# Seam row inside the last chunk of hop 0, and one operand of hop 1's large products in PSUM

### What is the reference?

```python
def _agg(ent, rel, head, tail, etype, fc_w, fc_b):
    a_input = jnp.concatenate([ent[head], ent[tail]], axis=-1)
    e_input = jnp.sum((a_input @ fc_w.T + fc_b) * rel[etype], axis=-1)
    e = jax.nn.leaky_relu(e_input, negative_slope=0.2)
    m = jax.ops.segment_max(e, head, num_segments=n)
    exp_e = jnp.exp(e - m[head])
    denom = jax.ops.segment_sum(exp_e, head, num_segments=n)
    alpha = exp_e / denom[head]
    return jax.ops.segment_sum(ent[tail] * alpha[:, None], head, num_segments=n) + ent
for _ in range(2):
    ent = _agg(ent, relation_emb, head, tail, edge_type, fc_w, fc_b)
    ent = ent / jnp.maximum(jnp.linalg.norm(ent, axis=-1, keepdims=True), 1e-12)
out = _layernorm(x + ent)
```

### Which lines change?

Two things change. In the last chunk of hop 0 the small operations of the seam's row stand between those of the chunk (`seam_max`, `seam_first`, `seam_weights`, `seam_turned`, `seam_sum`, `seam_row_0`, `seam_root`, `seam_norm`); the lookup of group 2 and the 20 scans follow it, and three seam gathers follow the first 14 tail gathers of hop 1. In hop 1 `held...` tiles in PSUM take the place of SBUF tiles for one operand of each large product or sum of two tensors (`typ`, `ex`, `decay`, `rd`, `rs`, `mean`, the capture mask, the heads' projections and the intermediate `held` of `finish`). The bodies cut from `seam_weights` and `seam_sum` are the lines of the old code after the loop. ScalarE's part follows it: it writes `held_ex` and `held_decay` in hop 1, and squares and roots the seam's row in the last chunk of hop 0.

```diff
-            for n in range(3):
+            for n in range(2):
                 look(n, psX)
                 project(NCN + n, (NCN + n) % 2)
 
...
                 pe.wait_ge(s_mat, 3 + 3 * h + 3)
                 te.matmul(psR[0][:, 0:CO], sxT[:, :], S[:, :, K], start=True, stop=True).then_inc(s_bc, 1)
                 if h == 0:
+                    project(NCH - 1, 1)
                     pe.wait_ge(s_v, NCH + 1)
                     pe.sem_inc(s_turn_pe, 1)
                     transposes(lambda k: rowO[:, 0, k, 0:C], 1, P, C, s_tr)
                     pe.wait_ge(s_trc, NCH + 1)
                     pe.wait_ge(s_pre, NCN + 1 + NCH)
                     products(1, P, C, s_pr)
+
+                    look(2, psM)
...
             pool.wait_ge(s_sw, 16)
-            for n, of, to, done in ((2, rows1, last_row, s_lr), (3, rows1, seam_row, s_sg), (3, head_xs, seam_x, s_sg)):
-                pool.indirect_dma_start(
-                    out=to, out_offset=None, in_=of,
-                    in_offset=bass.IndirectOffsetOnAxis(ap=seam_i[:, n:n + 1].bitcast(U32), axis=0)).then_inc(done, 16)
-
-
             def tails(j, b):
                 pool.wait_ge(s_idx, NCH + j + 1)
                 pool.sem_inc(s_turn, 1)
...
                     ).then_inc(s_wr[b], 16)
 
             tails(0, 0)
+            for n, of, to, done in ((2, rows1, last_row, s_lr), (3, rows1, seam_row, s_sg), (3, head_xs, seam_x, s_sg)):
+                pool.indirect_dma_start(
+                    out=to, out_offset=None, in_=of,
+                    in_offset=bass.IndirectOffsetOnAxis(ap=seam_i[:, n:n + 1].bitcast(U32), axis=0)).then_inc(done, 16)
+
             tails(1, 1)
...
+        flatT = psT[:, :, :].rearrange("p n x -> p (n x)")
+        held = flatT[:, 0:K * C].rearrange("p (k c) -> p k c", c=C)
+        held_A = flatT[:, 0:K * R].rearrange("p (k r) -> p k r", r=R)
+        held_typ = flatT[:, K * R:2 * K * R].rearrange("p (k r) -> p k r", r=R)
+        held_part = flatT[:, 1024 - CO - 1:1024]
+        small = flatT[:, 1024:1536]
+        held_end, small = small[:, 0:T], small[:, T:]
+        held_rd, held_rs, held_mean, held_iota, held_first, held_last = (
+            small[:, a:a + n] for a, n in ((0, K), (K, K), (2 * K, K), (3 * K, R), (3 * K + R, R), (3 * K + 2 * R, R)))
+        held_ex = psP[:, 1, 512 - 2 * K:512].rearrange("p (n k) -> p n k", n=2)
+        held_decay = psP[:, :, :].rearrange("p n x -> p (n x)")[:, 0:CO * (K + 1)].rearrange("p (c k) -> p c k", k=K + 1)
...
+            def seam_max():
+
+                ve.tensor_scalar(dg[:, 0, :], ident[:, :], mL, None, ALU.mult).then_inc(s_mat, 1)
+
+            def seam_first(fe):
+                link(ve.tensor_tensor(capm[:, :], mb[:, 1:K + 1], fe, ALU.mult))
+                link(ve.tensor_reduce(sv[:, 10:11], capm[:, :], AX.X, ALU.add))
+                link(ve.tensor_tensor(sv[:, 10:11], sv[:, 10:11], mF, ALU.add))
+
+            def seam_weights(h, mF_):
...
+            def seam_turned(h):
+                dve.wait_ge(s_bc, 6 + 3 * h + 2)
+                ve.tensor_copy(sxT[:, :], psM[:, P:2 * P]).then_inc(s_mat, 1)
+
+            def seam_sum(h, x0, rd_):
...
+            def seam_row_0():
+
+                link(ve.tensor_scalar(seam_v[:, :], first[:, 0:C], sv[:, 13:14], None, ALU.mult))
+                ve.tensor_tensor(seam_v[:, :], seam_v[:, :], seam_row[:, 0:C], ALU.add).then_inc(s_srow, 1)
+
+            def seam_root():
+                dve.wait_ge(s_ssq, 1)
+                ve.tensor_reduce(sv[:, 11:12], seam_sq[:, :], AX.X, ALU.add).then_inc(s_sask, 1)
+
+            def seam_norm():
+                dve.wait_ge(s_srt, 1)
+                link(ve.tensor_scalar(sv[:, 12:13], sv[:, 12:13], 1e-12, None, ALU.max))
+                link(ve.reciprocal(sv[:, 12:13], sv[:, 12:13]))
+                dve.wait_ge(s_dump[0], 16 * NP2)
+                ve.tensor_scalar(rowO[:, 0, 0, 0:C], seam_v[:, :], sv[:, 12:13], None, ALU.mult).then_inc(s_v, 1)
...
+                    iota_, end_, rd_ = ((kept_iota, kept_end, kept_rd) if kept else (iota_r, first_end, rd) if h == 0 else
+                                        (held_iota, held_end, held_rd))
+                    typ_, ex_, decay_, part_ = (typ, ex, decay, part) if h == 0 else (held_typ, held_ex, held_decay, held_part)
+                    link(ve.tensor_tensor(typ_[:, :, :], iota_[:, :].unsqueeze(1).to_broadcast([P, K, R]),
                                           wide(type_f[:, cc], K, R), ALU.is_equal))
                     if h == 0:
...
-                        fa, la = (cap[:, n * R:(n + 1) * R, :].rearrange("p r k -> p k r") for n in range(2))
-                        last_A = last_row[:, A0:A0 + R]
-                        link(ve.tensor_tensor(fa, first_A.unsqueeze(1).to_broadcast([P, K, R]), wide(in_first[:, cc], K, R), ALU.mult))
-                        link(ve.tensor_tensor(la, last_A.unsqueeze(1).to_broadcast([P, K, R]), wide(in_last[:, cc], K, R), ALU.mult))
+                        fa, la = held_A, cap[:, 0:R, :].rearrange("p r k -> p k r")
+                        link(ve.tensor_tensor(fa, held_first.unsqueeze(1).to_broadcast([P, K, R]), wide(in_first[:, cc], K, R), ALU.mult))
+                        if static and b == 0:
+                            dve.wait_ge(s_lr, 16)
+                            ve.tensor_copy(held_last, last_row[:, A0:A0 + R]).then_inc(s_lrc, 1)
+                            dve.wait_ge(s_lrc, 1)
+                        link(ve.tensor_tensor(la, held_last.unsqueeze(1).to_broadcast([P, K, R]), wide(in_last[:, cc], K, R), ALU.mult))
                         link(ve.tensor_tensor(fa, fa, la, ALU.add))
                         link(ve.tensor_tensor(fa, fa, AE[:, :, cc].rearrange("p r k -> p k r"), ALU.add))
...
+                    if seam:
+                        seam_max()
+                        seam_first(first_end[:, cc])
                     if nodes:
                         node_centre(j, b, i, kept)
                     link(ve.tensor_copy(XI[:, :, 0], S[:, :, K]))
                     dve.wait_ge(s_ex, x0 + j + 1)
                     link(ve.tensor_tensor(XI[:, :, 1:K + 1], Tl[:, :, 0:CO].rearrange("p k c -> p c k"),
-                                          ex[:, 1:2, :].to_broadcast([P, CO, K]), ALU.mult))
-                    link(ve.tensor_tensor_scan(S[:, :, :].rearrange("p c k -> p (c k)"), decay[:, :, :].rearrange("p c k -> p (c k)"),
+                                          ex_[:, 1:2, :].to_broadcast([P, CO, K]), ALU.mult))
+                    if seam:
+                        seam_weights(h, sv[:, 10:11])
+                    link(ve.tensor_tensor_scan(S[:, :, :].rearrange("p c k -> p (c k)"), decay_[:, :, :].rearrange("p c k -> p (c k)"),
                                                XI[:, :, :].rearrange("p c k -> p (c k)"), 0.0, ALU.mult, ALU.add))
...
+                        if seam:
+                            seam_turned(h)
                         if h == 0 and not static:
                             keep_A(j - 2, b)
                         fe = end_[:, cc]
                         link(ve.tensor_tensor(cap[:, :, :], SM[:, :, 1:K + 1], fe.unsqueeze(1).to_broadcast([P, CO + 1, K]), ALU.mult))
-                        link(ve.tensor_reduce(part[:, :], cap[:, :, :], AX.X, ALU.add))
-                        link(ve.tensor_tensor(first[:, :], first[:, :], part[:, :], ALU.add))
+                        link(ve.tensor_reduce(part_[:, :], cap[:, :, :], AX.X, ALU.add))
+                        link(ve.tensor_tensor(first[:, :], first[:, :], part_[:, :], ALU.add))
                         if nodes:
                             node_squares(j)
                         if taking and h == 1:
                             take_rows(taking[0], psM[:, 0:K])
                         if look:
                             choose(look[0], range(2))
+                        if seam:
+                            seam_sum(h, x0, sv[:, 13:14])
+                            seam_row_0()
 
                     def rest():
+                        if seam:
+                            seam_norm()
...
-                rd_, rs_ = (kept_rd, kept_rs) if kept else (rd, rs)
-                link(ve.tensor_tensor(vv, agg, wide(rd_[:, 0:K0], K0), ALU.mult))
-                ve.tensor_tensor(vv, vv, rowsH[:, :, 0:C], ALU.add).then_inc(s_sq, 1)
+                rd_, rs_ = (kept_rd, kept_rs) if kept else (rd, rs) if h == 0 else (held_rd, held_rs)
+                via, mean_ = (vv, mean) if h == 0 else (held[:, 0:K0, :], held_mean)
+                link(ve.tensor_tensor(via, agg, wide(rd_[:, 0:K0], K0), ALU.mult))
+                ve.tensor_tensor(vv, via, rowsH[:, :, 0:C], ALU.add).then_inc(s_sq, 1)
                 if h == 0:
                     free()
                 meanwhile[0]()
-                finish_norm(K0, root + 1, rs_)
+                finish_norm(K0, root + 1, rs_, between)
...
-                    link(ve.tensor_tensor(vv, vv, wide(rs[:, 0:K0], K0), ALU.mult))
```

(176 more changed lines are left out.)

### What did one profiled run look like?

How to read it: one execution, slowest core, us unless ns; L and a number is a source line. 1 busy time by engine, 2 the same in 40 slices (tenths; PEclk the granted TensorE clock), 3 DMA queues, 4 the chain that set the end, 5 groups by cost and what they waited for, 6 DMA issues and landing times. The chain is left out here.

```text
span 2619.0 us, 20561 instructions
## 1 busy us (share of the span) xinstructions
PE 986.8 (38%) x3413; PEld 613.2 (23%) x3413; DVE 1849.9 (71%) x3725; ACT 868.5 (33%) x1592; POOL 1752.1 (67%) x1607
## 2 busy tenths in 40 slices
PE   5466123333333333333244354353434434343300
PEld 5355111111111111111133233232322223232200
DVE  8999856765765665676766788676776767677663
ACT  3233046655655655665322111111111111111111
POOL 1000276777777777777772777777777777777776
PEclk9955555555555555555565566566566566666555
DMA  5355234454445445445341422122222212222110
GB/s 141 86 140 150 66 88 122 111 143 133 113 129 140 117 121 145 119 112 142 95 125 65 133 88 92 56 91 63 84 79 69 93 56 91 60 86 65 41 46 13
DMA packets 92081, 255.90 MB, mean 98 GB/s; under 512 B 32117, under 2 KB 39318, under 8 KB 92042
## 3 DMA queue, kind: packets, MB, share of 16 engines
q1 hardware_dynamic: 39859, 183.42, 22.9%
q0 software_dynamic: 50368, 71.78, 11.7%
q10 hardware_dynamic: 1815, 0.27, 0.1%
HBM read 157.80 MB, written 102.23 MB: 99 GB/s over the span
## 5 line engine op out<-in xcount | busy, mean ns | idle before, releaser
L588 POOL DMA_INDIRECT area<-rows,gi x1176 | 1279.7, 1088 | 416.9 <-issue 389.4
L636 POOL DMA_INDIRECT out<-area,place x392 | 457.9, 1168 | 119.4 <-issue 119.4
L787 PE MATMUL psR<-area,row_t 128*98 128x512 f16 (+1 forms) x896 | 302.7, 505 | 488.4 <-DVE area L1242 432.4
L770 PE MATMUL psR<-area 128*128 128x392 f16 x392 | 198.8, 507 | 289.7 <-ACT area L915 249.5
L787 PEld LDWEIGHTS psR<-area,row_t 128*98 128x98 f16 x896 | 143.0, 175 | 643.0 <-DVE area L1242 445.4
L956 ACT ACTIVATE area<-area 128x896 f32<-128x896 f32 x84 | 79.8, 950 | 583.9 <-DVE area L1323 430.5
L693 PE MATMUL psP<-V,vT 128*125 128x80 f32 (+2 forms) x794 | 181.4, 420 | 176.3 <-ACT vT L872 164.3
L943 ACT ACTIVATE ex<-dl 128x28 f32<-128x28 f32 x56 | 12.7, 226 | 683.6 <-DVE dl L1412 683.6
L915 ACT ACTIVATE area<-iota_h,half_hi 128x392 f16<-128x392 f16 x392 | 237.5, 606 | 0.0
L1391 DVE TENSOR_TENSOR sc<-area 128x280 f32<-128x280 f32 x28 | 12.7, 454 | 299.7 <-DMA area<-rows,gi 299.6
L796 PE MATMUL psT<-ones,area 98*128 98x1 f32 x700 | 152.6, 352 | 169.9 <-DVE area L1242 169.9
(11 more groups left out here) (289 smaller groups left out, 2295.7 us busy)
## 6 DMA issues: line engine op xcount, KB each, us to landing
rows<-area SPq DMA_DIRECT2D x50, 787.5 KB
area<-tail_digits SPq DMA_DIRECT2D x28, 896.0 KB, 4.4
rows<-area SPq DMA_DIRECT2D x28, 735.0 KB, 3.8
area<-rows SPq DMA_DIRECT2D x28, 735.0 KB, 4.2
area<-rows SPq DMA_DIRECT2D x25, 787.5 KB
area<-rows,gi POOLq DMA_INDIRECT x1176
head_xs<-area SPq DMA_DIRECT2D x28, 448.0 KB, 2.7
area<-head_xs SPq DMA_DIRECT2D x28, 448.0 KB, 4.9
```

The source lines that it names most:

```text
L588: pool.indirect_dma_start(out=to[:, b, k, 0:tab.shape[1]], out_offset=None, in_=tab, in_offset=bass.IndirectOffsetOnAxis(ap=gi[:, b, n, k: ...
L636: pool.indirect_dma_start(out=out, out_offset=bass.IndirectOffsetOnAxis(ap=place[:, b, k:k + 1].bitcast(U32), axis=0), in_=rowO[:, b, k, 0 ...
L770: te.matmul(psC, sign_lo[:, (s0 + k) % KS, :], sign_hi[:, (s0 + k) % KS, :], start=static and t0 + k == 0, stop=True, skip_group_check=True)
L787: te.matmul(psR[g % 2][0:HH, 0:w], row_t[:, n, c, :], hot_lo[:, c, 4 * g * P:4 * g * P + w], start=c == 0 and n == 0, stop=c == HB - 1 and ...
```

### How long did it take before?

| what | us |
|---|---|
| median of 3 runs | 2620.01 |
| lowest, highest | 2619.2, 2622.8 |
| the profiled execution, its own time | 2620.92 |
| its span in the profile | 2619.0 |
| VectorE busy | 1849.9 (71%) |
| GpSimd busy | 1752.1 (67%) |
| TensorE busy | 986.8 (38%) |
| ScalarE busy | 868.5 (33%) |
| mean granted TensorE clock | 0.574 of full speed |

### What happened to the run time?

New time over old: 0.9358, so faster.

The kernel with the change takes 2452.46 us (median; 2451.13 to 2453.91 in 8 runs) against 2620.93 us before (2619.2 to 2622.8 in 8 runs). The ratio is 0.9358, with a 95% interval of 0.9348 to 0.9368. The profiled execution has a span of 2451.4 us.

The account below looks back on a forecast made before the run. The prediction took GpSimd's gather and scatter issues to bound hop 1. From 2620 us it took 143 us for about 26 shorter chunks and 9 us for the seam: 2468 us, 8 in 10 between 2448 and 2500 us.

Parts of the forecast that it names:

- The step on the chunk's floor: Hop 1: with the long issues gone, a chunk takes 35.3 us plus 0.9 us for smaller operations, 36.2 us; about 143 us saved.
- The step on VectorE's slack: Hop 1: VectorE idles 8.2 us a chunk, so its own chain is about 33.5 us, below the chunk's 36.2 us.
- The step on the seam: Seam before hop 1: gathers start some 20 us sooner but collide with the backward scans over AE; 9 us saved.
- The way to the other side: Hop 1: PSUM operands slow every VectorE product, or its chain exceeds 42 us a chunk, giving 2630 us; slower: 0.02.

### Why was the prediction right?

**Main cause.** In the second hop GpSimd issues 14 gathers and 14 scatters a chunk without a pause, and this stream sets the time. A VectorE instruction with both inputs in SBUF holds up an issue that begins while it runs, until the instruction is over. The change puts one input of each large one into PSUM. The mean issue fell from 1.19 to 0.95 us (gather) and from 1.18 to 0.99 us (scatter), and a chunk from 41.6 to 35.6 us. With all these operands put back into SBUF and the seam left in its new place the kernel took 2611.4 us; with the whole change it takes 2452.5 us. That is 159 of the 168 us; the seam with its new order is the other 8.4 us. GpSimd's issues account for the 159 us by themselves: the 788 of the second hop take 768.7 us in all with the change and 928.9 us with the operands put back. That it is the inputs and not VectorE's work as such was shown by a product of some 2 us added to each chunk: with both inputs in SBUF it cost 36.9 us, with one in PSUM 4.5 us.

**How an issue is held.** Over hop 1 of the kernel before, by pairing each issue with the VectorE instruction that was running when it began (medians, 25 to 27 issues a row; the last column is the median of the issues that began beside the same instruction after the change):

| instruction before | inputs before | issue beside it, us | its end after the instruction's end, us | input moved | issue beside it after, us |
|---|---|---|---|---|---|
| product with 1/denominator | SM, rd | 2.10 | 0.79 | rd | 0.96 |
| product with exponentials | tail rows, ex | 1.99 | 0.81 | ex | 0.98 |
| scan | decay, XI | 1.90 | 0.79 | decay | 0.98 |
| product with the mask | SM, first_end | 1.88 | 0.82 | first_end | 0.94 |
| sum with the head's x | v, head x | 1.82 | 0.82 | v | 0.94 |

The durations differ, but the issue ends about 0.8 us after the VectorE instruction does: it waits for that end and then does the rest of its work. One such issue costs 0.9 to 1.1 us, and five of them a chunk make 4.9 us (mean of the five, less 0.96 us each) of the 6.0 us gained; by the same pairing the smaller sums and products of two SBUF inputs make the other 1.1 us. Reductions over 128x896 elements hold nothing (0.94 us beside them, median), nor do f32 sums and products with one input in PSUM (medians of 0.94 to 1.02 us); the issues that began while VectorE was idle took 0.98 us (median). But two SBUF inputs are not the only thing that holds an issue. The lookup's f16 products with a scalar (128x1792 elements, some 0.7 us each) have one SBUF input and write to SBUF, and the 45 issues that began inside one of 128 rows ended 0.8 to 0.9 us after its end too. They are short, so such an issue took 1.03 us (median, 1.23 us at most) and they cost some 0.2 us a chunk; the change leaves them as they are.

The Trainium skill, page "SBUF — State Buffer", section "Who interferes with whom", states that "A DVE instruction with two SBUF inputs contends with a GpSimd instruction that reads SBUF" (DVE is VectorE). The trace agrees: 2.10 us beside two SBUF inputs, 0.96 us with one of them in PSUM. Whether the indirect DMA is held because it reads its list of row numbers from SBUF was not tried and stays open.

**The step on the chunk's floor** took GpSimd's issues as the bound, expected the long ones to go, put the unheld issues at 35.3 us a chunk and added 0.9 us for what smaller operations would still cost, 36.2 us in all. The mechanism was right and this term was too large: the chunk measured 35.6 us, so the residue is 0.3 us. The 0.6 us over the 26 chunks of the forecast are 15.6 us, about the distance between the forecast of 2468 and the measured 2452.5 us. That it fits so closely is partly luck, for two smaller errors cancel: a chunk took 41.6 us before and not 41.7 us (2.6 us less), and 159 us at 6.0 us a chunk are 26.5 chunks and not 26 (3 us more).

**The step on VectorE's slack** said that its chain of 33.5 us would not become the bound. It held: once VectorE has caught up with GpSimd it still waits 2.7 us (median) a chunk for the scatters, so its chain is about 33 us. The start of the second hop shows the chain itself: there VectorE comes late and does not wait (0.13 us at most), and a chunk takes it 32.1 to 33.5 us with the change and 32.7 to 33.4 us before. The products with a PSUM operand take as long as before (1.67 us for SM by rd). An added VectorE product of 2.02 us a chunk with one input in PSUM brought the kernel only to 2457.0 us, and used this slack up.

**The step on the seam** took 9 us off, with gathers of the second hop that start some 20 us sooner but collide with the backward scans. With the seam's new order alone the kernel gained 8.4 us (6 to 13 us with the noise), its first tail gather started 16.0 us sooner and its first scores came 6.1 us earlier; with the whole change these are 17.6 us and 8.6 us. The gathers beside the scans took 1.39 to 1.66 us. Most of the earlier start is given back: VectorE is at the scans until 1444.7 us, then waits 1.8 us for the seam's gather that was moved behind 14 tail gathers, and GpSimd waits 5.2 us for the indices of the third chunk, whose gathers begin 7.9 us earlier than before. The prediction did not have these two waits.

**The way to the other side** was that PSUM operands would slow VectorE, or that its chain would exceed 42 us a chunk. Neither showed: VectorE's chain is about 33 us with either place of the operands, and the chunk is 35.6 us.

### What carries over to other kernels?

Where a stream of GpSimd's DMA issues sets the pace, look at its longest issues in the timeline and at what VectorE runs beside them: two-input instructions with both inputs in SBUF cost the issue stream, even where VectorE itself has time to spare (here it waited 8.2 us of each 41.6 us). Putting one input of each (a small broadcast operand does) into PSUM cost VectorE nothing here and freed the issues; an output in PSUM was no substitute (with the denominators alone back in SBUF and the output left in PSUM the kernel took 2482.9 us). Once this is done, compare the two chains again: here 2.7 us of slack are left between GpSimd's 35.6 us and VectorE's chain.

### What did the hardware show that was not expected?

An issue that begins just before a product with two SBUF inputs is not held. In the timeline of the kernel before, the first gather begins a few ns ahead of a product, the second 0.09 us after the next one has begun:

```profile
1911.47 0.94 POOL L588 DMA_INDIRECT area<-rows,gi  x1 [0.30 <-issue]
1911.47 1.12 DVE L1337 TENSOR_TENSOR area<-area,rs 128x896 f32<-128x896 f32 x1
...
1912.63 1.09 DVE L1338 TENSOR_TENSOR area<-area 128x896 f32<-128x896 f32 x1
1912.72 1.82 POOL L588 DMA_INDIRECT area<-rows,gi  x1 [0.30 <-issue]
```

So it was with all 23 issues of the second hop that began up to 10 ns ahead of the product of L1337: 0.94 to 0.95 us for 22 of them and 1.02 us for one. The product gave way a little, 1.11 to 1.13 us in place of the 1.09 us that it took where no issue began so close. An added product of 128x1792 elements took 2.04 us where an issue began 0.01 to 0.02 us ahead of it, and 2.02 to 2.03 us otherwise. The conflict is thus over a short part at the start of an issue: a held one does 0.79 to 0.88 us of its work after VectorE's end, out of 0.94 to 0.98 us, so by this estimate the part is the first 0.1 to 0.2 us.

The mean granted TensorE clock went from 0.574 to 0.821 of full speed between the two profiled executions, but not because of the change and with no effect that shows. The kernel before had 0.80 in six of eight further executions (2619.1 to 2623.2 us) and 0.574 and 0.580 in the other two (2621.0 and 2621.7 us). The windows view (busy us of each engine with its count, granted clock, DMA share, GB/s) of 300 to 700 us in the first hop, first before and then after:

```profile
300.00:700.00 400.00, 129.15 (x359) 57.10 (x359) 253.54 (x497) 220.76 (x459) 298.62 (x289) 0.50 0.46 119
```

```profile
300.00:700.00 400.00, 128.89 (x358) 57.00 (x358) 253.07 (x496) 220.20 (x457) 298.47 (x289) 1.00 0.45 119
```

The granted clock is 0.50 (1.2 GHz) in one and 1.00 (2.4 GHz) in the other, and in both GpSimd issued 289 gathers and TensorE was busy for 129 us. An edit of the changed kernel with one more product a chunk in the second hop alone had 0.50 again in this stretch and a mean of 0.577. From 1700 to 2300 us in the second hop, where the time was won, the clock was 0.61 before and 0.62 after.
